# Query, key and value projections with the 192 channels split as 128 and 64 in place of 96 and 96

### Which function is being tuned?

```python
x = x + _L0_conv_ref(_gn(x), ...)            # 8 experts of 512, top 2, and a shared one
t = _to_tokens(x)
t = t + _L1_attn_ref(_ln_t(t), ...)
t = t + _L1_ffn_ref(_ln_t(t), ...)           # 16 experts of 384, top 2, and a shared one

def _L1_attn_ref(x, w_qkv, w_out, b_out):    # HIDDEN = 192, 12 heads of 16
    qkv = jnp.einsum('bnc,fc->bnf', x, w_qkv).reshape(B, N, 3, H, D)
    qkv = jnp.transpose(qkv, (2, 0, 3, 1, 4))
    q, k, v = (qkv[0], qkv[1], qkv[2])
    att = jax.nn.softmax(jnp.einsum('bhxd,bhyd->bhxy', q, k) * SCALE, axis=-1)
    att = jax.nn.softmax(att * mask, axis=-1)
    out = jnp.einsum('bhxy,bhyd->bhxd', att, v)
    out = jnp.transpose(out, (0, 2, 1, 3)).reshape(B, N, C)
    return jnp.einsum('bnc,oc->bno', out, w_out) + b_out
```

### Which lines change?

The channels are taken as 128 and 64. High by high and low weight by high row over the first 128 channels stay as they are (two matmuls), with high weight by low row over them (a third). For the last 64 channels two partition halves are filled: the rows' high part stands in both halves, the weights' high part in the lower half and their low part in the upper, so that one matmul makes high by high and low by high together; a fifth takes the rows' low part, whose upper half is zeros. ScalarE casts in two pieces for each pair of tiles, copies the 64 partitions up, and writes the zeros once; VectorE makes the rows' low part in two pieces for each pair. The weights come in one load on 128 partitions, the last 64 channels twice. The first group of each half waits for the low rows only at its third matmul.

```diff
--- before.py
+++ after.py
@@ -157,6 +157,7 @@
         def by_partition(ap):
             return ap.rearrange("(p j) c -> p j c", j=NT)
+        REST = C - P
         const = sb("const", [P, C_ALL])
         ident = const[:, C_IDENT:C_IDENT + P]
         tri = const[:, C_TRI:C_TRI + P]
@@ -174,7 +175,6 @@
         with nc.sbuf_tensor("w_first", [P, E1 * NCH * 2 * I1], F32) as w_first:
             pass
-        REST = C - P
         gate_up = w_first[:].rearrange("p (e k i) -> p e k i", e=E1, k=2)
         fc1 = w_first[0:CH + 1, 0:E0 * NCH * I0].rearrange("p (e k i) -> p e k i", e=E0, k=NCH)
         o = E0 * NCH * I0
@@ -191,7 +191,7 @@
         a_end = E1 * NCH * 2 * I1
         a = a_end - (NCH * QKC * P + NCH * C)
         qkv_size = a_end - a
-        wqkv = w_first[0:CH, a:a_end]
+        wqkv = w_first[:, a:a_end]
         a -= NT * HEADS * HG
         v_tok = w_first[:, a:a + NT * HEADS * HG].rearrange("p (j h d) -> p j h d", j=NT, h=HEADS)
@@ -214,14 +214,18 @@
         k_low = sb("k_low", [P, HC, T], F32R)
         sb("behind_scores", [P, qkv_high - (a_end - behind)])
-        w_high = sb("w_high", [P, qkv_size], F32R)[0:CH]
+        w_high = sb("w_high", [P, qkv_size], F32R)
         sb("v_room", [P, a_end - qkv_high - 2 * qkv_size])
-        w_low = sb("w_low", [P, qkv_size], F32R)[0:CH]
-        def w_parts(k, c, m):
-            o = NCH * QKC * P + k * C if c is None else (k * QKC + c) * P
-            return w_high[:, o:o + m], w_low[:, o:o + m]
+        w_low = sb("w_low", [P, qkv_size], F32R)
+        QKV = QKC * P + C
+        def w_parts(c):
+            o, m = (QKC * P, C) if c is None else (c * P, P)
+            return w_high[:, o:o + m], w_low[:, o:o + m], w_high[:, QKV + o:QKV + o + m]
         w_second = sb("w_second", [P, E1 * (I1 // P) * C])
         fc2 = w_second[:, 0:E0 * (I0 // P) * C]
         per_expert = NCH * 2 * I1
@@ -366,6 +370,7 @@
         s_x = [sem(f"x_loaded_chunk{k}") for k in range(NCH)]
         s_qkvw, w_high_ready, w_low_ready, xn_low_ready = (
             sem("qkv_w_loaded"), sem("qkv_w_high_ready"), sem("qkv_w_low_ready"), sem("xn_low_ready"))
+        low_zeros, xn_rest_ready = sem("xn_low_zeros"), sem("xn_rest_ready")
         s_w13, s_tables = sem("w13_loaded"), sem("tables_loaded")
         filled = sem("fills_done")
         x_tok_in, s_fc2b, x_biased = sem("x_tok_loaded"), sem("fc2_bias_loaded"), sem("x_biased")
@@ -434,7 +439,8 @@
         SUMS_AT = TOKENS_IMG
-        PASSES = ((0, 0), (1, 0), (0, 1))
+        PASSES = ((0, 0, 0), (1, 0, 0), (0, 1, 0), (2, 0, 1), (2, 1, 1))
         plan = {
@@ -509,8 +515,7 @@
             sp.wait_ge(tp_out, NT // 2)
             sp.dma_start(by_partition(xn_rows[0]), xn_tok[:]).then_inc(xn_stored, 16)
-            sp.dma_start(wqkv[:, 0:NCH * QKC * P], d["wqk"].rearrange("p k c m -> p (k c m)")).then_inc(s_qkvw, 16)
-            sp.dma_start(wqkv[:, NCH * QKC * P:], d["wv"].rearrange("p k c -> p (k c)")).then_inc(s_qkvw, 16)
+            sp.dma_start(wqkv, d["wqkv"]).then_inc(s_qkvw, 16)
             sp.dma_start(gate_w[1][0:CH], d["gate1"]).then_inc(s_gate1, 16)
             sp.dma_start(gate_w[1][CH:CH + 1, 1, :], d["bias1"]).then_inc(s_gate1, 16)
             sp.dma_start(sh1[:], d["sh1"]).then_inc(s_sh1, 16)
@@ -619,10 +624,19 @@
                 if which == 0:
                     ins = nc.scalar.copy(xn_tok[:, 2 * n:2 * n + 2, :],
                                          src[:, 0:2 * C].rearrange("p (j c) -> p j c", c=C))
+                elif which == 1:
+                    nc.scalar.copy(xn_high[:, 0, 2 * n * P:(2 * n + 2) * P], src[:, 0:2 * P])
+                    ins = nc.scalar.copy(xn_high[0:REST, 1, 2 * n * P:(2 * n + 2) * P], src[0:REST, 2 * P:])
                 else:
-                    ins = nc.scalar.copy((xn_high if which == 1 else xn_t)[0:CH, :, 2 * n * P:(2 * n + 2) * P],
+                    ins = nc.scalar.copy(xn_t[0:CH, :, 2 * n * P:(2 * n + 2) * P],
                                          src[0:CH].rearrange("p (k t) -> p k t", k=NCH))
                 ins.then_inc(tp_out, 1)
+            if which == 1:
+                for n in pairs:
+                    act.wait_ge(tp_out, NT // 2 + n + 1)
+                    t = slice(2 * n * P, (2 * n + 2) * P)
+                    nc.scalar.copy(xn_high[REST:, 1, t], xn_high[0:REST, 1, t].bitcast(F32)).then_inc(xn_rest_ready, 1)
         def act_std(act, which, half):
@@ -699,8 +713,9 @@
         def act_blocks(act, L):
             act_block(act, L, 0)
             act_rows(act, L, 1)
-            act.wait_ge(s_qkvw, 32)
-            nc.scalar.copy(w_high, wqkv).then_inc(w_high_ready, 1)
+            act.wait_ge(s_qkvw, 16)
+            nc.scalar.copy(w_high[:, 0:QKV], wqkv[:, 0:QKV]).then_inc(w_high_ready, 1)
+            nc.scalar.copy(w_high[0:REST, QKV:], wqkv[0:REST, QKV:]).then_inc(w_high_ready, 1)
             with act.Fori(0, (L.NB - 1) // 2) as i:
                 for u in range(2):
                     b = i * 2 + (u + 1)
@@ -723,6 +738,11 @@
                     act_rows(act, L0, 0)
             act_blocks(act, L0)
+            act.wait_ge(filled, 1)
+            act.wait_ge(L0.slots_ps, 1)
+            nc.scalar.copy(xn_low[REST:, 1, :].rearrange("p (a b) -> p a b", b=E1),
+                           bc(before[REST:, 0, :], 1, [P - REST, T // E1, E1])).then_inc(low_zeros, 1)
             bring_back(act, L0, 1)
             act_std(act, 1, 0)
@@ -982,10 +1002,15 @@
             def w_low_parts():
-                dve.wait_ge(w_high_ready, 1)
-                for q in range(4):
-                    q = slice(q * qkv_size // 4, (q + 1) * qkv_size // 4)
+                for q in range(2):
+                    dve.wait_ge(w_high_ready, 1)
+                    q = slice(q * QKV // 2, (q + 1) * QKV // 2)
                     v.tensor_tensor(w_low[:, q], wqkv[:, q], w_high[:, q].bitcast(F32), ALU.subtract
+                                    ).then_inc(w_low_ready, 1)
+                for q in range(2):
+                    dve.wait_ge(w_high_ready, 2)
+                    q = slice(QKV + q * QKV // 2, QKV + (q + 1) * QKV // 2)
+                    v.tensor_tensor(w_high[REST:, q], wqkv[0:REST, q], w_high[0:REST, q].bitcast(F32), ALU.subtract
                                     ).then_inc(w_low_ready, 1)
             def hid_copy(L, b):
@@ -1123,8 +1148,10 @@
                 for n in pairs:
                     dve.wait_ge(tp_out, NT // 2 + n + 1)
                     t = slice(2 * n * P, (2 * n + 2) * P)
-                    v.tensor_tensor(xn_low[0:CH, :, t], bank[0:CH, tp_bank(1, n), :].rearrange("p (k t) -> p k t", k=NCH),
-                                    xn_high[0:CH, :, t].bitcast(F32), ALU.subtract).then_inc(xn_low_ready, 1)
+                    v.tensor_tensor(xn_low[:, 0, t], bank[:, tp_bank(1, n), 0:2 * P], xn_high[:, 0, t].bitcast(F32),
+                                    ALU.subtract).then_inc(xn_low_ready, 1)
+                    v.tensor_tensor(xn_low[0:REST, 1, t], bank[0:REST, tp_bank(1, n), 2 * P:],
+                                    xn_high[0:REST, 1, t].bitcast(F32), ALU.subtract).then_inc(xn_low_ready, 1)
             for j in range(NT // 2, NT):
                 add_tile(L0, j)
@@ -1468,8 +1495,14 @@
                     pe.wait_ge(xn_tok_ready, (which - 1) * NT + 2 * (n + 1))
                     for k in range(NCH):
                         for m in range(2):
-                            ins = pe.transpose(bank[0:CH, tp_bank(which, n), (k * 2 + m) * P:(k * 2 + m + 1) * P],
-                                               xn_tok[:, 2 * n + m, k * CH:(k + 1) * CH], ident)
+                            dst = bank[:, tp_bank(which, n), (k * 2 + m) * P:(k * 2 + m + 1) * P]
+                            row = xn_tok[:, 2 * n + m, :]
+                            if which == 2:
+                                ins = pe.transpose(dst[0:CH], row[:, k * CH:(k + 1) * CH], ident)
+                            elif k == 0:
+                                ins = pe.transpose(dst, row[:, 0:P], ident)
+                            else:
+                                ins = pe.transpose(dst[0:REST], row[:, P:], ident)
                     ins.then_inc(tp_ps, 1)
             for j in range(6):
@@ -1485,23 +1518,25 @@
             pe.wait_ge(L0.sum_ready, sum_no(L0, 2))
             out_tile(L0, 7)
             add_experts(L0, 7)
-            pe.wait_ge(xn_low_ready, 2)
+            pe.wait_ge(low_zeros, 1)
             pe.wait_ge(w_low_ready, 4)
             for n in range(2 * QKC):
                 c, half = n % QKC, n // QKC
                 if n == SECOND_HALF:
                     norm_transposes(1, 1)
                     pe.wait_ge(L0.sum_ready, NT)
-                if n == QKC:
-                    pe.wait_ge(xn_low_ready, 4)
+                if c == 0:
+                    pe.wait_ge(tp_out, NT // 2 + 2 * (half + 1))
                 if n >= 6:
                     pe.wait_ge(parts_ready, n - 5)
-                for k in range(NCH):
```

(26 more changed lines are left out.)

### What did one profiled run look like?

How to read it: one execution, slowest core, us unless ns; L and a number is a source line. 1 busy time by engine, 2 the same in 40 slices (tenths; PEclk the granted TensorE clock), 3 DMA queues, 4 the chain that set the end, 5 groups by cost and what they waited for, 6 DMA issues and landing times.

```text
span 441.6 us, 7990 instructions
## 1 busy us (share of the span) xinstructions
PE 405.3 (92%) x2303; PEld 299.3 (68%) x2304; DVE 261.9 (59%) x673; ACT 186.4 (42%) x463; POOL 128.2 (29%) x137
## 2 busy tenths in 40 slices
PE   0899998999999999988888877999899999999996
PEld 0755455776776998866666655745677888878885
DVE  3526424222222286789898974474587777777743
ACT  1124231222222125898787863331444445454410
POOL 4300224555554100000000000001265555555540
PEclk9999999999999999999999999899999999999999
DMA  8999301111100496000000086870011111110006
GB/s 207 279 272 356 73 22 37 39 46 46 42 24 10 143 299 265 1 1 1 1 1 1 2 230 199 204 212 14 16 36 37 43 35 39 45 50 23 0 0 214
DMA packets 17432, 39.41 MB, mean 89 GB/s; under 512 B 5711, under 2 KB 10869, under 8 KB 16962
## 3 DMA queue, kind: packets, MB, share of 16 engines
q1 hardware_dynamic: 9186, 29.66, 22.8%
q0 software_dynamic: 5280, 6.85, 5.3%
q10 hardware_dynamic: 2944, 2.62, 1.8%
HBM read 36.21 MB, written 7.93 MB: 100 GB/s over the span
## 4 chain that ended last, share of the span: by engine, by line
PE 81%; ACT 6%; DVE 5%; DMA 5%; issue 2%; ACTq 0%; DVEq 0%; SPq 0%; POOLq 0%
PE bank L1376 13%; PE bank L1287 12%; PE bank L1349 9%; PE bank L1354 9%; PE bank L1549 5%; PE bank L1365 5%; PE bank L1503 4%; PE bank L1565 3%; PE bank L1331 3%; DMA w_first<-y_rows 3%; PE bank L1360 2%; PE bank L1359 2%; PE bank L1273 2%; PE bank L1597 2%; ACT xn_t L760 2%
## 5 line engine op out<-in xcount | busy, mean ns | idle before, releaser
L554 POOL DMA_INDIRECT rows<-xn_rows,slot_tok x56 | 59.7, 1066 | 89.4 <-DVE slot_tok L940 53.2
L562 POOL DMA_INDIRECT y_rows<-y,slot_row x54 | 55.4, 1027 | 79.1 <-DVE y L1008 41.9
L1376 PE MATMUL bank<-w_second,hid_t 128*128 x370 | 69.4, 327 | 2.8 <-DVE hid_t L993 2.8
L1376 PEld LDWEIGHTS bank<-w_second,hid_t 128*128 128x128 f32 x370 | 58.8, 190 | 3.6 <-issue 3.5
L1354 PE MATMUL bank<-w_first,rows_t 128*128 x124 | 45.3, 488 | 0.4 <-issue 0.4
L1010 DVE TENSOR_TENSOR y<-bank,w_second 128x192 f32<-128x192 f32 x23 | 8.2, 357 | 60.3 <-PE bank L1376 60.3
L993 DVE COPY hid_t<-bank 128x384 f32<-128x384 f32 (+1 forms) x54 | 33.0, 612 | 18.0 <-PE bank L1365 12.9
L1349 PE MATMUL bank<-w_first,rows_t 96*128 (+1 forms) x92 | 43.4, 594 | 0.1
L659 ACT ACTIVATE act_h<-bank 128x512 f32<-128x512 f32 x23 | 13.7, 597 | 65.0 <-PE bank L1349 65.0
L602 POOL COPY act_h<-o_inv 128x256 f32<-128x256 f32 x12 | 4.8, 400 | 121.7 <-DVE o_inv L1174 121.7
L664 ACT ACTIVATE act_g<-bank 128x384 f32<-128x384 f32 x31 | 15.2, 491 | 49.0 <-PE bank L1360 49.0
(11 more groups left out here) (198 smaller groups left out, 791.1 us busy)
## 6 DMA issues: line engine op xcount, KB each, us to landing
w_first<-in_gate_up SPq DMA_DIRECT2D x16, 384.0 KB, 5.8
w_second<-in_down SPq DMA_DIRECT2D x1, 4608.0 KB, 17.4
w_first<-in_fc SPq DMA_DIRECT2D x1, 3072.0 KB
w_second<-in_fc SPq DMA_DIRECT2D x1, 3072.0 KB, 29.0
w_first<-in_gate_up_rest SPq DMA_DIRECT2D x16, 192.0 KB, 6.5
rows<-xn_rows,slot_tok POOLq DMA_INDIRECT x56, 2.7
y_rows<-y,slot_row POOLq DMA_INDIRECT x54, 2.3
w_first<-in_x_t SPq DMA_DIRECT2D x2, 384.0 KB, 4.6
```

Of the source, the lines that this page charges most:

```text
L554: pool.indirect_dma_start(rows[b % 2][:, 0:ROW[L.l]], None, xn_rows[L.l], bass.IndirectOffsetOnAxis(slot_tok[:, b:b + 1].bitcast(U32), 0), ...
L562: pool.indirect_dma_start(y_rows[L.l], bass.IndirectOffsetOnAxis(slot_row[:, b:b + 1].bitcast(U32), 0), y[b % 2][:], None, bounds_check=TO ...
L1376: ins = pe.matmul(bank[:, 1, 0:C], hid_t[:, tile(ic)], w(P, ic * C, C), start=(ic == 0), stop=(ic == L.IC - 1))
```

### How fast was the old version?

| | |
|---|---|
| median of 3 runs | 443.23 us |
| the profiled execution, its time / its span | 443.67 us / 441.6 us |
| granted TensorE clock, mean | 0.996 |
| PE busy (matmul) | 405.3 us, 92% |
| PEld busy (weight load) | 299.3 us, 68% |
| DVE busy | 261.9 us, 59% |
| ACT busy | 186.4 us, 42% |
| POOL busy | 128.2 us, 29% |
| share of the span in the chain that ended last | PE 81%, ACT 6%, DVE 5%, DMA 5%, issue 2% |
| of it the query and key matmuls (L1503) | 4% |

### What was expected?

The prediction took TensorE as the bound where the change acts. From 443.2 us it took 2.5 (queries and keys) and 0.1 (values), and added 0.1 for small waits: 440.7 us, range 438.4 to 442.8 us.

### What happened to the run time?

Change in run time: -0.49%.

The changed kernel takes 440.58 us (median of 15 runs), the kernel before 442.43 us beside it (15 runs, with the three above). The ratio is 0.9951, 95% interval 0.9929 to 0.9974: of 443 us that is 2.2 us less (1.2 to 3.1). The profiled execution took 439.43 us, its span is 437.5 us; eleven of the 15 runs were longer.

The account below looks back on a forecast made before the run.

Parts of the forecast that it names:

- the count of the query and key matmuls: Query and key stage, bound by TensorE: 12 of 72 matmuls removed, 2.7 us, of which 2.5 us stay.
- A matmul over 128 partitions costs what one over 96 does: Query and key matmuls: price follows the columns, 0.227 us for one of 512 columns, whatever the partitions.
- Part of the first half's saving is lost to VectorE: Second half's transposes wait for VectorE's normalized tiles: TensorE comes 0.68 us earlier there but gains only 0.44 us.
- The nine groups behind: Query and key groups after the second half's transposes: they keep their full saving, 9 x 0.227 = 2.04 us.
- Most of the values' saving is off the path: Value matmuls: 8 of 48 removed, 0.9 us, of which at most 0.1 us counts.
- ScalarE's chain does not hang on the values: ScalarE's exponentials, gapless until 187.86 us, next at 187.99 us: their chain hangs on the last key group.
- The added pieces cause no stall: ScalarE's six cast and copy pieces end near 169.4 us, before the seventh group's third matmul near 169.45 us.
- 0.1 us for small waits: Allowance for the added work, not tied to one place: 0.1 us added to the time.
- the bound of 169.4 us: End of ScalarE's six pieces, each taken at 0.54 us, a bound from above.
- The zero fill: Added zero writing, named with the larger weight load: both lie in idle time, so no time was added for them.

### Why was the prediction right, and which terms were off?

**The main cause is the count of the query and key matmuls.** There are 60 in place of 72, at 0.227 to 0.228 us each, which is 2.7 us; the transposes between them take 0.32 us more, and the stage goes from 17.23 to 14.87 us. These 2.36 us stand beside a measured gain of 2.2 us (442.43 to 440.58 us in medians, ratio 0.9951, 0.9929 to 0.9974). With a sixth matmul put back in each group and everything else left as changed, the stage took 17.30 us and the time was 442.98 us, 1.0018 times that of the kernel before. With five in the old layout, the low weight by high row product of the second 96 channels left out, the stage took 14.87 us and the time was 439.21 us, a ratio of 0.9948.

**A matmul over 128 partitions costs what one over 96 does: right.** The matmuls stand 0.227 to 0.228 us apart in either layout, and the weight load lasts 0.188 us in both. The Trainium skill says the same ("TensorE: Matmul & The Clock Gate", "Step-by-step: what each phase is for"): the streaming goes by the columns of the moving operand, one in a cycle, and the time of a weight load goes by columns, not by rows. It gives 216 ns from one matmul of 512 columns to the next; this trace shows 0.227 us, and the measurement decides.

**Part of the first half's saving is lost to VectorE: right in kind, the size came near by luck.** The prediction let the transposes behind the third group wait for the last normalized tile and kept 0.44 us of 0.68, the time of four transposes. It left out that TensorE had come 0.20 us after the last tile (165.16 against 164.96 us); four transposes behind that tile end at 165.40 in place of 166.04 us, and its own rows so give 0.64 us. What was kept is 0.38 us: the tiles are ready at 164.33 us and the matmuls go on at 165.03 us, 0.70 us later, and before it was 164.96 and 166.04 us, 1.08 us. Both pairs of tiles were waited for and not only the last: the weight loads idled 0.39 and 0.19 us ahead of them, and the two transposes behind each wait took 0.41 and 0.36 us in place of 0.22. The nine groups behind gained 12.24 - 10.25 = 1.99 us, predicted 2.04.

**Most of the values' saving is off the path: right in kind, the term was too small.** The prediction allowed at most 0.1 us of 0.9, as ScalarE had a gap of only 0.13 us ahead of the first exponential of transposed attention. The stretch from the last key cast to that exponential fell from 9.68 to 9.38 us, 0.30 us. The step that failed is that ScalarE's chain does not hang on the values: at two places it did. Its first copy of values started 0.31 us after the exponential ahead of it, waiting for TensorE, and starts 0.11 us after it with five matmuls; 0.12 of these 0.20 us are left at the next exponential, which may then wait for VectorE's maximum of the scores (not shown). The other 0.18 us or so are at the first exponential of transposed attention itself, which had waited for TensorE's transposes (0.34 us after the last accumulator read began, now 0.15 us). With the sixth matmul put back for the values alone the stretch took 9.66 us, with it put back for queries and keys alone 9.38 us.

**The added pieces cause no stall: right for the stage. Of the rest, 0.1 us for small waits was too little.** ScalarE's six pieces ended at 167.46 us, not at the bound of 169.4 us, as they start 0.26 us apart and not 0.54. The stage has the same 14.87 us with them and, in the old layout with five matmuls, without them. The zero fill took 1.04 us from 140.70 us, ahead of an idle time of 6.75 us, and the weights, now one load of 960 KB, are first read at 57.48 us, before it was 58.48 us.

VectorE, however, idles 0.51 us before its statistics at the last image, in place of 0.15 us, in all four kernels in the new layout and in neither in the old. That lies on the chain and takes back what the values gave. From the first exponential of transposed attention to the second layer's first shared matmul it is 94.49 us after (184.69 to 279.18) and 94.20 us before (187.99 to 282.19). Why it comes is open; in the same four profiles one more packet stands on an instruction queue (11 against 10), which no run ties to it.

**The whole: near the measured time, in part by luck.** In the profiles the change is worth 2.36 + 0.30 - 0.29 = 2.4 us; 2.5 us were predicted and 2.2 us measured (1.2 to 3.1). But the runs hint at a larger price of the new layout than the 0.36 us that the profiles place. In medians, with six matmuls a group it took 442.98 us and the old layout 441.74 us; with five, 440.58 and 439.21 us, from two comparisons. Counting only runs at a granted clock of 0.999 or more, these are 442.85 against 441.64 us and 440.4 against 439.11 us. That is 1.2 to 1.4 us each time. By the ratios to the kernel before it is 0.8 us at six (0.0 to 1.6) and 0.1 us at five (0.9951 and 0.9948, each with an interval some 2 us wide). So the price is not settled, and if it is 1.2 us, some 0.8 us of it have no place yet. Counted at the full clock, the changed kernel gains about 1.2 us on the kernel before (440.4 against 441.64 us). The measured 2.2 us also holds runs of over 443.2 us, seven of 15 of the kernel before and two of 15 of the changed one; whether the change makes such runs rarer is not shown. The closeness of the time itself, 440.7 us predicted and 440.58 us measured, owes 0.8 us to the start: it was counted from 443.23 us, the median of three runs, where 15 runs of the same kernel have a median of 442.43 us.

**Not the change: what else is in the 4.1 us between the two profiled spans.** 1.64 us is the granted clock of 0.50 at four matmuls of the second layer's shared expert in the kernel before (3.36 us against 1.72). It came again in a kernel with six matmuls for queries and keys alone (2.59 us), and not in one with six everywhere, so it does not follow the count. 0.64 us was there before the stage began; the six profiles reach it between 160.41 and 161.50 us, in no order of the layouts. And 0.55 us go the other way, between those four matmuls and the end (156.60 against 156.05 us), in the old layout with five matmuls as well (156.59 us).

### What carries over to other kernels?

When a contraction is split into chunks and each operand into high and low parts, count the matmuls by full partitions: where the last chunk is half or less, two products fit into one matmul, at the price of one by columns. The gain is the count times the spacing in the trace, but only in stretches where TensorE is the bound, and the five matmuls took 2.36 us off this stage whichever layout they had; before adding the products up, look for the engine whose instruction ends last at each seam (the transposes behind the third group kept 0.38 of 0.68 us, the values 0.30 of 0.9 us). Copies and casts added to another engine cost a stage nothing when they end before the matmul that needs them, as here, and the order of the products, with the late operand third, leaves them time. That does not make them free for the kernel: VectorE lost 0.36 us far behind the stage, and in medians the new layout took 1.2 to 1.4 us more than the old at the same count. So price a change of layout by two kernels with the same count of matmuls, and by their times as well as by the stage.

### What I had not expected of the hardware

Half-width casts on ScalarE start 0.26 us apart though each lasts 0.37 us, so four halves and two copies took 1.90 us where two whole ones took 1.07. A cast on 64 partitions costs what one on 128 does (0.37 us for 256 columns). And the granted clock fell to 0.50 for a few us at the start of the second layer's shared expert in two of six profiles of nearly the same program. The eight transposes and four matmuls there took 4.54 and 4.45 us in those two, and 2.85 us in the changed kernel, so it cost 1.6 to 1.7 us each time.
